# Moving the destination one-hots of the attention scores from ScalarE to VectorE, in 16-bit integers

## The chip, the cores and the metric

The kernel runs on one core of one Trainium2 chip. The metric is the device time of one execution in microseconds (us). TensorE is called PE below, VectorE DVE, ScalarE ACT, GpSimd POOL and SyncE SP, as in the profile.

## The reference

A layer norm and a ReLU over 6250 nodes of 128 features, then one graph layer over 200,000 edges, sorted by destination: two mesh convolutions, then attention in 8 heads of 16, added to the input. What matters here is the attention's score for each edge and its maximum per destination node:

```python
q = (h @ qw + qb).reshape(n, H, HD)
k = (h @ kw + kb).reshape(n, H, HD)
v = (h @ vw + vb).reshape(n, H, HD)
logits = (q[dst] * k[src]).sum(-1) * scale + (edge_attr @ ew + eb)
amax = jax.ops.segment_max(logits, dst, num_segments=n)
pe = jnp.exp(logits - amax[dst])
```

`dst` has 200,000 integers between 0 and 6249, in rising order, far denser at the low nodes than at the high ones.

## The kernel before

The edges are padded to 392 tiles ("supers") of 512 edges. The nodes are cut into 49 blocks of 128, and into 392 windows of 16 nodes. Most of the 512 edges of a tile point to nodes of one block; where they cross a block's edge, the tile has two blocks. A packed word per tile, made in the setup and kept in `ranges`, holds the first and last block and the first and last window of the tile; each engine that needs them reads the word into registers (`span`, L580) and loops over the blocks or windows with `pairs` (L598).

The stages follow each other with a barrier of all engines in between: setup, layer norm, `tab1`, `conv1`, `node1`, `tab2`, `conv2`, `node2`, `tab3`, the attention scores (`logits_pass`), `node_maxima`, `softmax_pass`, `node3`. Only the setup and `logits_pass` are touched.

**In `logits_pass`** `q[dst]` is not gathered. PE multiplies a 0/1 matrix, 128 nodes of a block by 512 edges (the "pick", `lg_pick`, bf16, two halves used in turn), by the block's query rows, which lie in SBUF as three bf16 parts in `dst_parts` (L663, 12 products a pick). To make the pick, SP copies the tile's 512 destinations to all 128 partitions as f32 (L1219, 256 KB, into a part of `acc` that is free in this stage), and ACT computes (dst - node)^2 into `apart` (L644) and then relu(1 - that) (L648), which is 1 where the edge points to the partition's node and 0 elsewhere.

All five engines run the same software pipeline over the tiles, one Python function `body(stage)` each, in which `stage(lag)` is the tile that is `lag` tiles behind. `slots` (L104) writes out four tiles to a loop turn, since the buffers are four deep. Within a tile, the order on each engine is the order of the code:

- SP: load indices (L1216), destinations (L1219), edge features (L1220); store v of tile s-2 (L1224); load digits of tile s-4 (L1229).
- POOL: four gathers of k and v rows for tile s (L1243).
- PE: zero the bank (L1260), the products with the pick of tile s-1 (L663), its edge bias (L1266); the turned logits of tile s-5 (L1274); for tile s-6 the destinations again (L1282) and the logits spread over partitions (L1286).
- ACT: for each pair of windows of tile s-7 two squares `far` (L1306); small copies (L1312, L1317); `by_head` (L1322); then the pick of tile s (L644, L648).
- DVE: product of query and gathered k of tile s-2 (L1357), its sum per head (L1367), a remainder (L1372), the logits (L1375), another remainder (L1380); then for each pair of windows of tile s-7 first the maxima kept of the pair before (L1349) and two masked maxima over all edges (L1391), which read `far`.

ACT writes `far` for a pair only when DVE has used the one before, and DVE waits for it. The helper `hold` (L76) is a wait and a semaphore increment.

**In the setup** DVE turns the destinations into f32 (`rows_f`, L342) and SP stores them as `dst_rows` (L284). Later SP stores the edge features' three bf16 parts nine times, 1568 KB each, as `ea_parts` (L315); that these have landed (`ea_out`) is waited for only at the end of the layer norm (L453). At the end of the setup's block SP waits for `rows_out` and others.

Of the kernel before, what the change touches and what calls it, by code (L numbers as in the profile page):

```python
# [26 lines left out]
I32 = mybir.dt.int32  # L27
ALU = mybir.AluOpType
# [3 lines left out]
P = 128  # L32
# [7 lines left out]
SUPER = TILES * P  # L40
DEPTH = 4
ITERS = -(-N_EDGES // (DEPTH * SUPER))
SUPERS = DEPTH * ITERS
# [6 lines left out]
TAB_P = SUPERS // 4  # L50
# [59 lines left out]
def build(nc, io, out):  # L110
    ctx = ExitStack()
    with ctx:
# [22 lines left out]
        dst_rows = dram("dst_rows", [SUPERS, SUPER])  # L135
        dst_digits = dram("dst_digits", [2, EDGES], BF16)
# [98 lines left out]
        rows_f = st.enter_context(nc.sbuf_tensor("rows_f", [TAB_P, 4, SUPER], F32))  # L235
        ends_f = st.enter_context(nc.sbuf_tensor("ends_f", [TAB_P, 4, 2], F32))
# [13 lines left out]
        with st:  # L250
            iota_done, dst_in, weights_in, step = sem("iota_done"), sem("dst_in"), sem("weights_in"), sem("setup_step")
            digits_out, ranges_out, ranges_in = sem("digits_out"), sem("ranges_out"), sem("ranges_in")
            rows_out, ea_in, ea_cut, ea_left, ea_out = (sem(x) for x in ("rows_out", "ea_in", "ea_cut", "ea_left", "ea_out"))
            w_split, w_out, w_edge_in, x_in = (sem(x) for x in ("w_split", "w_out", "w_edge_in", "x_in"))
            bias_in, bias_split, bias_out = (sem(x) for x in ("bias_in", "bias_split", "bias_out"))
            with nc.Block() as block:
# [9 lines left out]
                def _(sp):  # L266
# [49 lines left out]
                    sp.wait_ge(rows_out, 16)  # L316
# [15 lines left out]
                def _(dve):  # L332
# [31 lines left out]

                    dve.wait_ge(iota_done, 5)
# [268 lines left out]
        def pick_act(act, S, picks, counters, ends, dst, apart, ready):  # L634


            reg, turn = counters

            def body(blk):
                q = value(act, reg, 1)  # L640

                act.wait_ge(*ready)
                hold(act, picks.made, q, S["act_paced"])
                act.activation(apart, dst, ACT.Square, bias=neg_node[:, bass.ds(blk, 1)]).then_inc(picks.apart_made, 1)  # L644

                act.wait_ge(picks.used, q)
                hold(act, picks.apart_made, q, S["act_paced"])
                act.activation(picks.buffer(act, turn), apart, ACT.Relu, bias=one_col[:, 0:1], scale=-1.0).then_inc(picks.made, 1)  # L648
                next_pair(act, reg, turn)
            pairs(act, ends, body)  # L650

# [522 lines left out]
        def logits_pass():  # L1174

            with ExitStack() as st:
# [6 lines left out]
                def deep(name, shape, dt=F32):  # L1183
# [11 lines left out]
                spare = [acc[:, :, :].rearrange("p b c -> p (b c)")[:, n * SUPER:(n + 1) * SUPER] for n in range(DEPTH + 5)]  # L1195
                dst, masked, far, apart = spare[:DEPTH], spare[DEPTH:DEPTH + 2], spare[DEPTH + 2:DEPTH + 4], spare[DEPTH + 4]
                S = edge_sems("lg", ("set", "sp_paced", "pool_paced", "act_paced",
                                     "dve_paced", "dst_again", "query", "prod", "dots", "logits", "first_part", "rest", "second_part", "parts",
                                     "turned", "by_head", "spread", "far", "top", "top_kept", "windows", "topped"),
# [6 lines left out]
                with nc.Block() as block:  # L1206
                    @block.sync
                    def _(sp):
                        sp.wait_ge(S["set"], 1)

                        def body(stage):
                            if stage(0):
                                s, r, k = stage(0)

                                hold(sp, S["rows_in"][r], 16 * TILES * k, S["sp_paced"])
                                sp.dma_start(idx[r][:, :], io["src_idx"][bass.ds(s, 1), :, :].rearrange("a p j -> (a p) j")).then_inc(S["idx_in"][r], 16)  # L1216

                                hold(sp, S["query"], s - (DEPTH - 1), S["sp_paced"])
                                sp.dma_start(dst[r], dst_rows[bass.ds(s, 1), :].to_broadcast([P, SUPER])).then_inc(S["dst_in"][r], 16)  # L1219
                                sp.dma_start(ea[r][0:9 * ED, :], ea_parts[:, bass.ds(s * SUPER, SUPER)]).then_inc(S["ea_in"][r], 16)  # L1220
                            if stage(STORE_V):
                                s, r, k = stage(STORE_V)
                                hold(sp, S["rows_in"][r], 16 * TILES * (k + 1), S["sp_paced"])
                                sp.dma_start(v_edges[bass.ds(s, 1), :, :].rearrange("a p (j c) -> (a p) j c", c=D),  # L1224
                                             rows[r][:, :, D:2 * D]).then_inc(S["v_out"][r], 16)
                            if stage(LOAD_DIGITS):
                                s, r, k = stage(LOAD_DIGITS)
                                hold(sp, S["dst_again"], s - (DEPTH - 1), S["sp_paced"])
                                sp.dma_start(digits[r][:, :], dst_digits[:, bass.ds(s * SUPER, SUPER)]).then_inc(S["digits_in"][r], 16)  # L1229
# [60 lines left out]
                    def _(act):  # L1290
                        seen, picked = counter(act, "lg_seen", 1), picks.counters(act)
                        act.sem_inc(picks.made, 1)

                        def body(stage):
# [28 lines left out]
                            if stage(0):  # L1323
                                s, r, k = stage(0)
                                pick_act(act, S, picks, picked, span("act", s)[0], dst[r], apart, (S["dst_in"][r], 16 * (k + 1)))
# [7 lines left out]
                    def _(dve):  # L1333
                        seen, before = counter(dve, "lg_seen", 1), counter(dve, "lg_before", 0)
# [16 lines left out]
                        def body(stage):  # L1351
# [21 lines left out]
                            if stage(LOGIT):  # L1373
                                dve.wait_ge(S["dots"], s + 1)
                                dve.scalar_tensor_tensor(logits[:, bass.ds(s, 1), :].rearrange("p a c -> p (a c)"), dots[:, :], HD ** -0.5,  # L1375
                                                         edge_bias, ALU.mult, ALU.add).then_inc(S["logits"], 1)
                            if stage(PARTS):
# [3 lines left out]
                            if stage(TOP):  # L1381
# [13 lines left out]
                                pairs(dve, win_ends, couple, 2)  # L1395
                        slots(dve, TOP + 1, body)
# [293 lines left out]
```

## Time and profile before

| | |
|---|---|
| median of 3 runs | 8507.77 us (8500.81 to 8507.99) |
| the profiled execution, its time | 8507.99 us |
| its span, first to last instruction | 8505.9 us |
| busy over the span | PE 72%, DVE 63%, POOL 59%, ACT 54% |
| mean granted clock of PE | 0.824 |
| attention scores, first to last instruction | 4784 to 6990 us |

The page divides the span into stretches, lists the costliest groups of instructions and what ended the idle time before each. Times are us unless a row says ns. "Idle before" is idle time of that engine ahead of the instruction; "<-" names what it waited for, and "issue" means that the profile shows nothing that it waited for: the engine's own queue was computing addresses, counting or branching. A queue's own work has a q behind the engine's name (DVEq). The span lies 2.1 us below the execution's own time.

### The profile page before, as it was taken

What the parts mean: (1) busy time and instruction counts of PE and PEld (TensorE: products, weight loads), DVE (VectorE), ACT (ScalarE), POOL (GpSimd) and SP (SyncE); (2) the same over time, 40 slices, a digit from 0 to 9 for tenths busy, and PEclk for the clock granted to TensorE, in tenths of its full rate; (3) what the DMA queues carried; (4) which work ended last, traced back from release to release, by engine and by line L of the source; (5) the groups of instructions that cost most, each with busy time, mean ns of one, the idle gap of its engine ahead of it and who ended that gap; (6) DMA issues with size and microseconds to landing.
All of it is one profiled execution on the core that took longest, in us unless ns stands there. A gap on an engine that the chain in (4) does not pass through costs nothing. (4 is left out here: it accounts for less than half of the span.)

```text
span 8505.9 us, 252052 instructions
## 1 busy us (share of the span) xinstructions
PE 6158.8 (72%) x44185; PEld 3969.5 (47%) x44285; DVE 5351.6 (63%) x14017; ACT 4605.8 (54%) x7842; POOL 5039.8 (59%) x5122
## 2 busy tenths in 40 slices
PE   2778888888648888888885577777666657777774
PEld 1455555555435555555553433434333324555553
DVE  5666676777666666777776466666666664444445
ACT  3445555555334555555552467777777765555552
POOL 0777777777427777777773377777666533332221
PEclk9899999999869999999997655555555559999996
DMA  4454555555315555445552477777666545554442
GB/s 152 132 133 134 135 135 133 135 135 135 80 54 135 134 134 134 134 134 134 135 133 58 137 215 217 218 211 206 195 187 180 167 125 174 158 154 148 139 138 73
DMA packets 1002205, 1233.71 MB, mean 145 GB/s; under 512 B 305427, under 2 KB 647422, under 8 KB 1000674
## 3 DMA queue, kind: packets, MB, share of 16 engines
q1 hardware_dynamic: 776358, 718.99, 29.3%
q0 software_dynamic: 225792, 514.10, 22.6%
q8 instruction: 20, 0.33, 0.0%
q14 instruction: 35, 0.29, 0.0%
HBM read 1091.01 MB, written 141.49 MB: 145 GB/s over the span
## 5 line engine op out<-in xcount | busy, mean ns | idle before, releaser
L823 POOL DMA_INDIRECT conv_rows<-src_table,conv_idx x3136 | 3106.7, 991 | 955.3 <-issue 916.9
L1243 POOL DMA_INDIRECT lg_rows<-kv_table,lg_idx x1568 | 1482.0, 945 | 797.2 <-issue 598.7
L663 PE MATMUL ps<-dst_parts,lg_pick 128*128 x5268 | 668.3, 304 | 673.4 <-ACT lg_pick L648 665.9
L743 PEld LDWEIGHTS ps<-conv_vals,conv_hot 128*128 128x128 f32 x7024 | 917.4, 191 | 505.6 <-issue 348.3
L887 ACT ACTIVATE conv_sq<-ps 128x512 f32<-128x512 f32 x784 | 468.1, 597 | 1109.2 <-PE ps L853 1001.5
L847 PE MATMUL ps<-conv_rows,ident_b 128*128 128x512 bf16 x2352 | 645.6, 383 | 526.1 <-DMA conv_rows<-src_table,conv_idx 477.7
L743 PE MATMUL ps<-conv_vals,conv_hot 128*128 128x129 f32 x7024 | 939.6, 276 | 108.9 <-DVE acc L729 107.7
L926 DVE TENSOR_REDUCE conv_var<-conv_sq 128x32 f32<-128x512 f32 x784 | 536.8, 685 | 759.6 <-ACT conv_sq L887 734.6
L663 PEld LDWEIGHTS ps<-dst_parts,lg_pick 128*128 x5268 | 522.0, 132 | 1054.6 <-issue 1023.4
L1391 DVE CUSTOM_DVE_ANT_0 acc<-ps,acc 128x512 f32<-128x512 f32 x976 | 635.5, 689 | 551.6 <-ACT acc L1306 491.5
L1501 POOL TENSOR_TENSOR sm_vals<-sm_v,sm_vals 128x512 f32<-128x512 f32 x392 | 415.1, 1059 | 953.5 <-ACT sm_vals L1565 953.5
L648 ACT ACTIVATE conv_pick<-conv_apart,one_col 128x512 f32 x878 | 633.7, 722 | 457.1 <-PE ps L663 302.7
L708 DVE TENSOR_TENSOR conv_hot<-conv_node_row,dst_cols 128x512 f32 (+1 forms) x878 | 605.7, 690 | 387.6 <-PE ps L743 314.8
L1530 PE MATMUL ps<-sm_vals,sm_hot 128*128 128x136 f32 x3512 | 570.3, 309 | 367.7 <-issue 169.0
L1306 ACT ACTIVATE acc<-ps,neg_win 128x512 f32<-128x512 f32 x976 | 622.0, 685 | 382.2 <-issue 329.0
L868 PE MATMUL ps<-conv_y,ident 128*128 128x512 f32 x1568 | 807.1, 596 | 3.6 <-DVE conv_y L956 3.6
L663 PE MATMUL ps<-dst_parts,conv_pick 128*128 x10536 | 767.2, 221 | 8.0 <-issue 3.7
L892 ACT ACTIVATE conv_vals<-ps 128x512 f32<-128x512 f32 x784 | 468.1, 597 | 408.1 <-PE ps L868 407.9
L1530 PEld LDWEIGHTS ps<-sm_vals,sm_hot 128*128 128x128 f32 x3512 | 477.9, 205 | 423.2 <-issue 227.8
L663 PEld LDWEIGHTS ps<-dst_parts,conv_pick 128*128 x10536 | 608.3, 98 | 114.5 <-issue 24.2
L644 ACT ACTIVATE conv_apart<-conv_dst,neg_node 128x512 f32<-128x512 f32 x878 | 628.1, 715 | 40.2 <-DMA conv_dst<-dst_rows 20.1
L956 DVE TENSOR_TENSOR conv_y<-conv_y,conv_gamma 128x512 f32<-128x512 f32 x784 | 545.5, 696 | 15.0
(230 smaller groups left out, 9993.4 us busy)
## 6 DMA issues: line engine op xcount, KB each, us to landing
conv_dst<-dst_rows SPq DMA_DIRECT2D x784, 256.0 KB
acc<-dst_rows SPq DMA_DIRECT2D x392, 256.0 KB
v_edges<-lg_rows SPq DMA_DIRECT2D x392, 256.0 KB
sm_dst<-dst_rows SPq DMA_DIRECT2D x392, 256.0 KB, 3.3
sm_v<-v_edges SPq DMA_DIRECT2D x392, 256.0 KB, 2.6
conv_rows<-src_table,conv_idx POOLq DMA_INDIRECT x3136
conv_ea<-ea_parts SPq DMA_DIRECT2D x784, 36.0 KB
lg_rows<-kv_table,lg_idx POOLq DMA_INDIRECT x1568
```

Of the source, the lines that this page charges most:

```text
L644: act.activation(apart, dst, ACT.Square, bias=neg_node[:, bass.ds(blk, 1)]).then_inc(picks.apart_made, 1)
L648: act.activation(picks.buffer(act, turn), apart, ACT.Relu, bias=one_col[:, 0:1], scale=-1.0).then_inc(picks.made, 1)
L663: last = pe.matmul(to[:, j, :], names, part, start=False, stop=False, skip_group_check=True)
L708: dve.tensor_tensor(hot[:, :, :], node_row[:, bass.ds(blk, 1), :].to_broadcast([P, TILES, P]), dst_cols[:, bass.ds(TILES * s, TILES)].unsq ...
L743: last = pe.matmul(bank(SUMS[g])[:, 0:self.width], self.hot[g][:, j, :], vals[:, j, 0:self.width], start=(j == 0), stop=(j == TILES - 1))
L823: pool.indirect_dma_start(rows[r][:, j, :], None, src_table, bass.IndirectOffsetOnAxis(idx[r][:, j:j + 1], 0)).then_inc(S["rows_in"][r], 16)
L847: last = pe.matmul(bank(MSG[r]).rearrange("p (j c) -> p j c", c=D), ident_b[:, :], rows[r][:, :, p * D:(p + 1) * D], start=(p == 0), stop= ...
L868: pe.matmul(bank(SHIFT[r % 2]).rearrange("p (j c) -> p j c", c=D), ident[:, :], y[r % 2][:, :, :], start=False, stop=True, skip_group_chec ...
L1243: pool.indirect_dma_start(rows[r][:, j, :], None, kv_table, bass.IndirectOffsetOnAxis(idx[r][:, j:j + 1], 0)).then_inc(S["rows_in"][r], 16)
L1306: act.activation(far[h], bank(AGAIN[r % 2]), ACT.Square, bias=neg_win[:, bass.ds(w + h, 1)], scale=PEN).then_inc(S["far"], 1)
L1391: dve.tensor_tensor_reduce(masked[h], bank(SPREAD_TO[r % 2]), far[h], 1.0, NEG, ALU.subtract, ALU.max, top[:, h:h + 1]).then_inc(S["top"], 1)
L1530: last = pe.matmul(bank(SUMS[r % 2])[:, 0:ACC_W], hot[r % 2][:, j, :], vals[r][:, j, :], start=(j == 0), stop=(j == TILES - 1))
```

## The change

The destinations are also stored as 16-bit integers: the setup casts them to `rows_h` on DVE (int32 to int16, 98 x 2048) and SP stores them to `dst_half` behind the `ea_parts` stores; the end of the block waits for that store too. In `logits_pass` SP loads the tile's destinations from `dst_half` (128 KB) into four buffers of their own, and the pick is made by DVE with one comparison of the 16-bit destinations with the partition's node (`pick_dve`), in place of ACT's two operations. It stands on DVE between the logits (L1375) and the second remainder (L1380). At the end of each tile DVE waits for its own picks and counts `picked`, for which SP waits, as well as for `query`, before it refills a destination buffer. The convolutions and the softmax keep ACT's picks.

```diff
@@ setup @@
+        rows_h = st.enter_context(nc.sbuf_tensor("rows_h", [TAB_P, 4 * SUPER], I16))
...
-                    sp.wait_ge(rows_out, 16)
+                    sp.wait_ge(half_made, 1)
+                    sp.dma_start(dst_half.rearrange("(p c) e -> p (c e)", c=4), rows_h[:, :]).then_inc(rows_out, 16)
+                    sp.wait_ge(rows_out, 32)
...
+                    dve.tensor_copy(rows_h[:, :], rows_i[:, :]).then_inc(half_made, 1)
                     dve.wait_ge(iota_done, 5)
@@ beside pick_act @@
+        def pick_dve(dve, S, picks, counters, ends, dst, ready):
+            reg, turn = counters
+            def body(blk):
+                q = value(dve, reg, 1)
+                dve.wait_ge(*ready)
+                hold(dve, picks.used, q, S["dve_paced"])
+                dve.tensor_scalar(picks.buffer(dve, turn), dst, node_of[:, bass.ds(blk, 1)], None, ALU.is_equal).then_inc(picks.made, 1)
+                next_pair(dve, reg, turn)
+            pairs(dve, ends, body)
@@ logits_pass @@
-                spare = [acc[:, :, :].rearrange("p b c -> p (b c)")[:, n * SUPER:(n + 1) * SUPER] for n in range(DEPTH + 5)]
-                dst, masked, far, apart = spare[:DEPTH], spare[DEPTH:DEPTH + 2], spare[DEPTH + 2:DEPTH + 4], spare[DEPTH + 4]
+                spare = [acc[:, :, :].rearrange("p b c -> p (b c)")[:, n * SUPER:(n + 1) * SUPER] for n in range(4)]
+                dst, masked, far = deep("dst", [P, SUPER], I16), spare[:2], spare[2:]
...
@@ SP @@
                                 hold(sp, S["query"], s - (DEPTH - 1), S["sp_paced"])
-                                sp.dma_start(dst[r], dst_rows[bass.ds(s, 1), :].to_broadcast([P, SUPER])).then_inc(S["dst_in"][r], 16)
+                                hold(sp, S["picked"], s - (DEPTH - 1), S["sp_paced"])
+                                sp.dma_start(dst[r][:, :], dst_half[bass.ds(s, 1), :].to_broadcast([P, SUPER])).then_inc(S["dst_in"][r], 16)
@@ ACT @@
-                            if stage(0):
-                                s, r, k = stage(0)
-                                pick_act(act, S, picks, picked, span("act", s)[0], dst[r], apart, (S["dst_in"][r], 16 * (k + 1)))
@@ DVE @@
                                 dve.scalar_tensor_tensor(logits[:, bass.ds(s, 1), :].rearrange("p a c -> p (a c)"), dots[:, :], HD ** -0.5,
                                                          edge_bias, ALU.mult, ALU.add).then_inc(S["logits"], 1)
+                            if stage(0):
+                                s0, r0, k0 = stage(0)
+                                pick_dve(dve, S, picks, picked, span("dve", s0)[0], dst[r0][:, :], (S["dst_in"][r0], 16 * (k0 + 1)))
                             if stage(PARTS):
...
                                 pairs(dve, win_ends, couple, 2)
+                            if stage(0):
+                                hold(dve, picks.made, value(dve, picked[0], 1), S["picked"])
```

## Rows read from the trace of the kernel before

**Rows 1.** Table by stage: stretch, length, busy us, clock, DMA share, GB/s
```profile
4784.00:5600.00 816.00, 584.46 (x3728) 318.02 (x3728) 501.00 (x1559) 562.97 (x1112) 611.13 (x647) 0.50 0.78 215
5600.00:6980.00 1380.00, 911.98 (x5850) 502.05 (x5850) 884.82 (x2824) 995.62 (x1912) 870.84 (x922) 0.50 0.65 182
```

**Rows 2.** The grouped lines of 4784 to 6990 us, costliest first
```profile
L663 PE MATMUL ps<-dst_parts,lg_pick 128*128 x5268 | 668.3, 304 | 673.4 <-ACT lg_pick L648 665.9 <-issue 7.5
L1391 DVE CUSTOM_DVE_ANT_0 acc<-ps,acc 128x512 f32<-128x512 f32 x976 | 635.5, 689 | 551.6 <-ACT acc L1306 491.5 <-issue 23.4 <-DVE tops L1349 21.4
...
L1357 DVE TENSOR_TENSOR lg_prod<-ps,lg_rows 128x512 f32<-128x512 f32 x392 | 269.8, 688 | 114.6 <-DMA lg_rows<-kv_table,lg_idx 97.0 <-issue 16.9
```

**Rows 3.** POOL in order of time: start, duration, what, idle before
```profile
5301.76 0.95 POOL L1243 DMA_INDIRECT lg_rows<-kv_table,lg_idx  x1 [0.30 <-issue]
```

**Rows 4.** DVE in order of time, a tile with one pair of windows
```profile
5300.16 0.69 DVE L1357 TENSOR_TENSOR lg_prod<-ps,lg_rows 128x512 f32<-128x512 f32 x1
...
5301.75 0.19 DVE L1375 SCALAR_TENSOR_TENSOR logits<-lg_dots,ps 128x32 f32 x1
...
5302.27 0.16 DVE L1349 TENSOR_TENSOR tops<-tops,lg_top 128x2 f32 x1 [0.23 <-issue]
5304.02 0.69 DVE L1391 CUSTOM_DVE_ANT_0 acc<-ps,acc 128x512 f32<-128x512 f32 x1 [1.59 <-ACT acc L1306]
...
5305.25 0.69 DVE L1357 TENSOR_TENSOR lg_prod<-ps,lg_rows 128x512 f32<-128x512 f32 x1
```

**Rows 5.** DVE in order of time, a tile with two pairs
```profile
6604.72 0.69 DVE L1391 CUSTOM_DVE_ANT_0 acc<-ps,acc 128x512 f32<-128x512 f32 x1 [0.95 <-ACT acc L1306]
...
6606.18 0.16 DVE L1349 TENSOR_TENSOR tops<-tops,lg_top 128x2 f32 x1
6606.62 0.69 DVE L1391 CUSTOM_DVE_ANT_0 acc<-ps,acc 128x512 f32<-128x512 f32 x1 [0.28 <-PE ps L1286]
```

**Rows 6.** ACT in order of time, around the pick
```profile
5304.69 0.59 ACT L1322 ACTIVATE lg_by_head<-ps 24x512 bf16<-24x512 f32 x1
5305.50 0.72 ACT L644 ACTIVATE acc<-acc,neg_node 128x512 f32<-128x512 f32 x1 [0.22 <-issue]
5306.42 0.72 ACT L648 ACTIVATE lg_pick<-acc,one_col 128x512 f32 x1 [0.20 <-ACT acc L644]
5307.85 0.69 ACT L1306 ACTIVATE acc<-ps,neg_win 128x512 f32<-128x512 f32 x1 [0.70 <-issue]
```

**Rows 7.** Block-range reads by the ACT and DVE queues, min/median/max ns
```profile
L580 ACTq TENSOR_LOAD <-ranges x781: 273/280/947, 4789.8 to 6978.3; - x196
...
L580 DVEq TENSOR_LOAD <-ranges x390: 299/305/768, 4820.3 to 6979.3; - x195
```

**Rows 8.** DVE with a scalar from SBUF, three shapes, min/median/max ns
```profile
L368 DVE TENSOR_SCALAR ident<-iota_row,pid_f x1: 288/288/288, 23.6 to 23.6; 128x128 f32<-128x128 f32 x1
...
L377 DVE TENSOR_SCALAR win_node<-win_node,lane_f x1: 427/427/427, 52.4 to 52.4; 128x393 f32<-128x393 f32 x1
...
L918 DVE TENSOR_SCALAR conv_beta_rows<-conv_beta_parts,ident x2: 256/301/346, 239.6 to 2520.1; 128x128 bf16<-128x128 bf16 x2
```

**Rows 9.** A DVE operation beside a gather, in the first convolution
```profile
L207 DVE TENSOR_SCALAR conv_var<-conv_var x392: 194/196/451, 249.4 to 4550.1; 128x64 f32<-128x64 f32 x196
...
318.52 0.94 POOL L823 DMA_INDIRECT conv_rows<-src_table,conv_idx  x1 [0.30 <-issue]
...
319.04 0.44 DVE L207 TENSOR_SCALAR conv_var<-conv_var 128x64 f32<-128x64 f32 x1
319.15 0.68 DVE L949 TENSOR_TENSOR conv_y<-ps,conv_rstd 128x512 f32<-128x512 f32 x1
```

**Rows 10.** The stores of ea_parts in the setup, and DVE's first LayerNorm operation
```profile
L315 SPq DMA_DIRECT2D ea_parts<-dst_parts x9: 427/1246/1267, 78.3 to 86.7; - x9
...
DMA to landing us min/median/max: 5.3/17.2/27.1
...
88.89 1.09 DVE L425 TENSOR_REDUCE ln_mean<-hidden 128x7 f32 x1 [22.51 <-PEq L256]
```

More of the change, by code:

```diff
@@ L27 @@
 I32 = mybir.dt.int32
+I16 = mybir.dt.int16
 ALU = mybir.AluOpType
@@ L135, in build @@
         dst_rows = dram("dst_rows", [SUPERS, SUPER])
+        dst_half = dram("dst_half", [SUPERS, SUPER], I16)
         dst_digits = dram("dst_digits", [2, EDGES], BF16)
@@ L253, in build @@
             rows_out, ea_in, ea_cut, ea_left, ea_out = (sem(x) for x in ("rows_out", "ea_in", "ea_cut", "ea_left", "ea_out"))
+            half_made = sem("half_made")
             w_split, w_out, w_edge_in, x_in = (sem(x) for x in ("w_split", "w_out", "w_edge_in", "x_in"))
@@ L1193, in logits_pass @@
                 top = b("top", [P, 2])
-                spare = [acc[:, :, :].rearrange("p b c -> p (b c)")[:, n * SUPER:(n + 1) * SUPER] for n in range(DEPTH + 5)]
-                dst, masked, far, apart = spare[:DEPTH], spare[DEPTH:DEPTH + 2], spare[DEPTH + 2:DEPTH + 4], spare[DEPTH + 4]
+                spare = [acc[:, :, :].rearrange("p b c -> p (b c)")[:, n * SUPER:(n + 1) * SUPER] for n in range(4)]
+                dst, masked, far = deep("dst", [P, SUPER], I16), spare[:2], spare[2:]
                 S = edge_sems("lg", ("set", "sp_paced", "pool_paced", "act_paced",
                                      "dve_paced", "dst_again", "query", "prod", "dots", "logits", "first_part", "rest", "second_part", "parts",
-                                     "turned", "by_head", "spread", "far", "top", "top_kept", "windows", "topped"),
+                                     "turned", "by_head", "spread", "far", "top", "top_kept", "windows", "topped", "picked"),
                               ("idx_in", "dst_in", "digits_in", "ea_in", "rows_in", "v_out"))
@@ L1290, in _ @@
                     def _(act):
-                        seen, picked = counter(act, "lg_seen", 1), picks.counters(act)
-                        act.sem_inc(picks.made, 1)
+                        seen = counter(act, "lg_seen", 1)
                         def body(stage):
@@ L1333, in _ @@
                     def _(dve):
-                        seen, before = counter(dve, "lg_seen", 1), counter(dve, "lg_before", 0)
+                        seen, before, picked = counter(dve, "lg_seen", 1), counter(dve, "lg_before", 0), picks.counters(dve)
+                        dve.sem_inc(picks.made, 1)
                         dve.sem_inc(picks.used, 2)
```

## The prediction

> **What bounds the kernel now.** I read the page's slices first, to find the stage that the change touches: the attention scores, 4784 to 6990 us, one quarter of the span. The table by stage [rows 1] says that no engine is full there: of 2196 us ACT is busy 1559, PE 1496, POOL 1482, DVE 1386, and TensorE is granted 0.50 of its clock, the 1.2 GHz level, from end to end. So I went to the grouped lines [rows 2] and asked who waits for whom. POOL runs four gathers for each of 392 tiles of 512 edges, 1568 in all. PE idles 666 us for ACT's pick (L648), DVE idles 491 us for ACT's far (L1306). Those waits name ACT, but they are not all worth the same.
>
> A gather takes 0.94 to 0.95 us and the next starts 0.30 us later [rows 3]: 1.25 us each, 5.0 us a tile, 1960 us for all. Up to 5600 us the stage makes 647 gathers in 816 us (1.26 us each) [rows 1]: there POOL is the bound, and ACT's waits cost nothing. After 5600 us it makes 922 in 1380 us (1.50 each): there POOL idles, because more tiles span two or more pairs of windows, and ACT and DVE work on each pair in turn. The most that the stage could give back is 2196 - 1960, some 235 us less its filling and draining of about 40.
>
> What matters for this change is how much room DVE has, for DVE takes the work. In a tile with one pair of windows [rows 4] DVE goes from L1357 to L1349 in 5302.27 - 5300.16 = 2.11 us; L1349 to the first masked maximum needs 0.44 where nothing is late (6606.18 to 6606.62 [rows 5]); two maxima take 5305.25 - 5304.02 = 1.23. That is 3.78 us with no wait on anybody, 1.90 of it (6604.72 to 6606.62 [rows 5]) for the pair. 976 maxima are 488 pairs. All DVE work of the stage is 392 x 1.88 + 488 x 1.90 = 737 + 927 = 1664 us, so DVE has 2196 - 1664 = 532 us of room. Note that this is more than "busy" says: the 1.88 has gaps in which the queue of DVE computes addresses and counts, and these are as much in the way as arithmetic.
>
> **The change part by part.** *ACT loses* L644 and L648, 0.72 us each [rows 6], for each of 439 picks (5268 products at 12 a pick [rows 2]), and one read of the block range per tile. In a tile that is from L644's start back to L644's own issue gap: 0.22 + 0.72 + 0.20 + 0.72 = 1.86 us [rows 6]. ACT then has under 3 us of work in a one-pair tile and is out of every loop.
>
> *DVE gains* one TENSOR_SCALAR per pick. Its duration: a 4-byte one with a scalar read from SBUF takes 288 ns for 128 columns and 427 for 393 [rows 8], 0.525 ns a column and 221 ns fixed, so 490 ns for 512 columns. The 16-bit one of 128 columns took 256 at the least [rows 8], 35 ns over the fixed part, 0.27 a column: 0.36 us for 512. The new one is 16-bit in and out; I take 0.36, with 0.49 as the upper end.
>
> *DVE gains the issue work around it*, and this is the larger part. The code for a pick reads a packed word from SBUF, cuts out two ends, opens a loop, waits for the transfer and for the free half, and forms two addresses, before the operation can start; behind it come the counters and the branch. On ACT the same code lies between L1322's start and L644's start, 5304.69 to 5305.50, 0.81 us [rows 6]; a read of the word takes DVE 305 ns where it takes ACT 280 [rows 7], so I scale to 0.88 us. On DVE it starts behind L1375 (it stands after that in program order, and L1375 itself waits for L1367), so nothing is left running to cover it: L1375 lasts 0.19. Behind the pick, ACT has 1.43 us from L648 to L1306 [rows 6], 0.72 of it L648, and the rest loop end, tile end and another read; I give the loop end 0.2 us beyond the operation. Per tile: 0.88 + 0.36 + 0.20 = 1.44 us. Bounds: if half of the 0.88 ran under L1375 and L1367, 1.0; with the 0.49 and with a further 0.2 of address work, 1.75. Queued behind the pick on DVE stand L1380 (wanted by PE a tile later) and the whole pair of windows; both come 1.44 later in each tile.
>
> *Second picks*: 439 - 392 = 47, at 0.36 + 0.2, about 28 us. *The wait at the end of the tile* for the pick's own completion, which lets SP refill the buffer: the pick is long done, 0.15 us of queue work, under the last maximum (0.69 us) in three tiles of four and in the open where the loop turns: 98 x 0.15 = 15. *Gaps of issue* ahead of L1357, mostly where the loop turns, are 17 us today [rows 2] and stay.
>
> *DVE beside POOL.* A one-input operation from SBUF to SBUF, such as the new one, can meet a gather. L207 is one: 196 ns, up to 451, and the row at 319.04 lasts 0.44, to 319.48, just when the gather from 318.52 ends at 319.46 [rows 9]. But the operation behind it started at 319.15 as ever: the delay falls on the completion, by 0.26 at most, and PE uses the pick a tile later. I count 0, and 439 x 0.26 = 114 us as the upper end. The Trainium skill ("SBUF — State Buffer", Who interferes with whom) has the pair of ports locked by whichever instruction came first for the whole of that instruction. The row shows a hold of a quarter of the gather's 0.94 us only; by the rule the term would be the one of the fourth rival.
>
> *PE, SP and DMA.* PE gets its pick from another engine, one tile ahead of its use, and works 1496/392 = 3.8 us a tile [rows 1]: hidden. The transfer of dst halves to 128 KB; DMA is at 0.78 and 0.65 of its time [rows 1] and gains. SP's additional wait is for a tile three back: hidden. ACT's far squares run a tile ahead of DVE's maxima, their wait goes.
>
> *Setup.* The cast (98 x 2048, int32 in) lies in DVE's idle time ahead of L372: 0. The new store of dst_half is another matter. SP issues it behind the nine ea_parts stores, and the block ends only when it has landed; today it ends without waiting for them. They are issued up to 86.7 us and land up to 27.1 us after issue [rows 10], the last at about 113.8. Everything on SP's queue lands in turn: median 17.2 though an issue takes 1.2. So dst_half lands at about 115.5 and the LayerNorm, whose first DVE operation now starts at 88.89 [rows 10], starts at 116. The LayerNorm was the cover of the stores; without it they stand in series: +27 us. Bounds 0 (it overtakes) and 30.
>
> *Sum.* DVE in the stage: 1664 + 392 x 1.44 (564) + 28 + 15 + 17 = 2288, plus 12 us in which the first seven tiles, without maxima, go at POOL's pace (7 x (5.0 - 1.88 - 1.44) = 12): 2300, against 2196: +104. POOL's 5.0 us is below the new one-pair tile of 3.78 + 1.44 + 0.1 = 5.3, so DVE bounds all of the stage, first half too. With the setup: 8508 + 104 + 27 = 8639 us. (The profiled run took 8507.99, the median of three is 8507.77; the sum holds for both.)
>
> **Rivals.**
> 1. *DVE becomes the bound* (above), 8639; own range 8565 to 8735: from 1.25 to 1.68 us a tile. For it: the gaps of rows 4 and 6. Against it: the 1.44 is read from another engine.
> 2. *DVE keeps room, ACT's waits really go*: faster. If most of the issue work ran under L1367 and only 0.6 us a tile came on top, a one-pair tile would take POOL's 5.0, a two-pair one 3.78 + 1.90 + 0.6 = 6.3: 296 x 5.0 + 96 x 6.3 + 25 = 2110, -86, with the setup 8449. It decides below 1.44 - 131/392 = 1.11 us a tile. Against it: L1375 is the last thing in front of the pick and lasts 0.19.
> 3. *The stage stays as it is and the setup alone pays*: gains in the two-pair tiles (ACT-bound now) make up for losses in the one-pair ones. 8535.
> 4. *The ports*: each pick also waits for the rest of a gather, which runs 0.945 of 1.25 us: 0.76 x 0.47 x 439 = 157 us on DVE, 8796. The 319.15 row speaks against it.
>
> **How the numbers follow.** Chances 0.74, 0.11, 0.10, 0.05. A kernel like this can be told from no change at about 0.2%, 17 us. Slower: all of 1 and 4 and most of 3, 0.86; same, 0.03 (the rest of 3); faster, 0.11. The range: 8500 takes in rival 3 and a low price per tile, 8735 a high one; rival 2's centre and rival 4 are left out.
>
> **What the changed profile would show.** Right: L1357 to L1357 of a one-pair tile near 5.3 us and flat from start to end, DVE's wait for ACT gone from 491 us to some tens, POOL's gaps longer from the first tile, the pick at 0.36 us starting about 1.1 us behind L1375's start; first LayerNorm operation at 115 or 116 us. Wrong: gathers still 1.25 us apart up to 5600 (then the price per tile is below 1.2), the pick at 0.7 or more (no 16-bit rate), DVE operations behind it late, LayerNorm still at 89.

## The result, and the profile after

The changed kernel takes 8704.15 us (median of 4 runs, 8701.71 to 8711.42), the kernel before 8504.29 beside it (4 runs, 8496.29 to 8507.99). The ratio is 1.0238, with a 95% interval of 1.0220 to 1.0255: slower by 200 us. The forecast was 8639, 131 slower; the time lies in the range of 8500 to 8735.

Line numbers move: L1357 (the product) is now L1376, L1367 (the sum) L1386, L1375 (the logits) L1394, L1349 (the kept maxima) L1368, L1391 (the masked maxima) L1413, L1306 (`far`) L1327, L1243 (the gathers) L1265. DVE's comparison is L669, the read of the tile's word L587.

The first view to read is the product's row, before and after. Its first and last start span 391 tiles.

```profile
L1357 DVE TENSOR_TENSOR lg_prod<-ps,lg_rows x392: 684/687/693, 4793.7 to 6964.3; 128x512 f32<-128x512 f32 x196
```

```profile
L1376 DVE TENSOR_TENSOR lg_prod<-ps,lg_rows x392: 684/685/692, 4823.3 to 7161.1; 128x512 f32<-128x512 f32 x196
```

The first product starts 29.6 us later. From first to last it takes 2337.8 us instead of 2170.6, 167.2 more. Behind the last product nothing changed (8505.9 - 6964.3 = 1541.6 before, 8701.6 - 7161.1 = 1540.5 now). So the loss sits in two places: 30 us before the stage, 167 in it.

**In the stage** the grouped lines of 4800 to 7220 us answer to [rows 2]:

```profile
L1265 POOL DMA_INDIRECT lg_rows<-kv_table,lg_idx x1568 | 1485.7, 948 | 958.5 <-issue 496.0 <-DVE lg_prod L1376 331.6 <-DMA lg_idx<-in_src_idx 130.9
L1413 DVE CUSTOM_DVE_ANT_0 acc<-ps,acc 128x512 f32<-128x512 f32 x976 | 635.4, 688 | 144.6 <-DVE tops L1368 125.1 <-PE ps L1308 16.3 <-ACT acc L1327 2.3
L1327 ACT ACTIVATE acc<-ps,neg_win 128x512 f32<-128x512 f32 x976 | 634.5, 687 | 952.7 <-DVE lg_top L1413 902.3 <-issue 48.5 <-PE ps L1304 2.0
L684 PE MATMUL ps<-dst_parts,lg_pick 128*128 x5268 | 634.4, 308 | 6.0 <-DVE lg_pick L669 4.9
L1376 DVE TENSOR_TENSOR lg_prod<-ps,lg_rows 128x512 f32<-128x512 f32 x392 | 269.3, 687 | 26.1 <-DMA lg_rows<-kv_table,lg_idx 14.6 <-issue 6.7
```

The waits that the change was aimed at are gone: PE's wait for the pick fell from 666 us to 5, DVE's wait for ACT's `far` from 491 to 2. Now ACT waits 902 us for DVE, and POOL 332 us for DVE's product. DVE waits for nearly nobody: it is the bound. The table by stage shows it from the start, in answer to [rows 1] (length, then busy us of PE, PE's weight loads, DVE, ACT, POOL, granted clock, DMA share, GB/s):

```profile
4814.00:5630.00 816.00, 537.17 (x3497) 299.30 (x3498) 532.75 (x1609) 339.70 (x727) 575.01 (x607) 0.50 0.66 178
5630.00:7190.00 1560.00, 922.51 (x6089) 524.18 (x6087) 1048.47 (x3237) 671.73 (x1426) 910.69 (x961) 0.52 0.56 148
```

In the first 816 us POOL now makes 607 gathers (1.34 us each), where it made 647 before. DVE is busy for only 65% of that stretch, although it sets the pace: its queue's work is not counted as busy. To see it, read a one-pair tile in order of time, the answer to [rows 4] (start, duration, what, idle before):

```profile
5325.32 0.69 DVE L1376 TENSOR_TENSOR lg_prod<-ps,lg_rows 128x512 f32<-128x512 f32 x1
...
5326.87 0.19 DVE L1394 SCALAR_TENSOR_TENSOR logits<-lg_dots,ps 128x32 f32 x1
5328.40 0.35 DVE L669 TENSOR_SCALAR lg_pick<-lg_dst,node_of 128x512 int16 x1 [1.34 <-issue]
5328.83 0.19 DVE L1402 TENSOR_TENSOR lg_parts<-lg_rest,lg_parts 128x32 bf16<-128x32 f32 x1
5329.30 0.16 DVE L1368 TENSOR_TENSOR tops<-tops,lg_top 128x2 f32 x1 [0.28 <-issue]
5329.80 0.69 DVE L1413 CUSTOM_DVE_ANT_0 acc<-ps,acc 128x512 f32<-128x512 f32 x1 [0.33 <-DVE tops L1368]
...
5331.17 0.69 DVE L1376 TENSOR_TENSOR lg_prod<-ps,lg_rows 128x512 f32<-128x512 f32 x1
```

This tile takes 5.85 us, with 1.34 us of nothing but queue work ahead of a comparison of 0.35. Its sum over the stage stands in the comparison's own row and the waits under it:

```profile
L669 DVE TENSOR_SCALAR lg_pick<-lg_dst,node_of x439: 352/353/594, 4818.1 to 7151.0; 128x512 int16 x147
its engine sat idle before it (us, times) until:
  issue: 412.7, 436
```

For experiments I use two numbers worked out from all the trace's DVE records of the stage. The *slot* is the mean time from one product's start to the next, of the 294 tiles with one pair of windows and of the 92 with two. The *price* is the slot without the idle time ahead of the product, and without what idle time ahead of a masked maximum goes beyond 0.28 us (which it has even where nothing is late), minus the same of the kernel before (3.81 and 5.69 us): what DVE's own tile has grown by. Second picks and any wait in front of the pick are in it.

| kernel | slot, one pair | slot, two pairs | price, one / two |
|---|---|---|---|
| before | 5.12 | 6.96 | - |
| after | 5.51 | 7.53 | 1.66 / 1.74 |

294 x 0.39 + 92 x 0.57 = 167 us: the slots account for all that the stage lost.

**In the setup**, DVE's first LayerNorm operation, in answer to [rows 10]:

```profile
115.95 1.09 DVE L432 TENSOR_REDUCE ln_mean<-hidden 128x7 f32 x1 [49.77 <-PEq L260]
```

It started at 88.89, so 27.1 us later.

### The profile page after: what moved, and what is told of

Its sections match the earlier page's. It is cut to its first block and busy times, and to the rows that moved or that the text cites. A ratio compares the mean times of both kernels' runs of the same rounds, so it can differ in the third digit from the quotient of the medians.

```text
span 8701.6 us, 251909 instructions
## 1 busy us (share of the span) xinstructions
PE 6115.6 (70%) x44185; PEld 3967.9 (46%) x44285; DVE 5542.8 (64%) x14457; ACT 4053.9 (47%) x6964; POOL 5050.9 (58%) x5122
## 5 line engine op out<-in xcount | busy, mean ns | idle before, releaser
L1265 POOL DMA_INDIRECT lg_rows<-kv_table,lg_idx x1568 | 1485.7, 948 | 958.5 <-issue 496.0
L1327 ACT ACTIVATE acc<-ps,neg_win 128x512 f32<-128x512 f32 x976 | 634.5, 687 | 952.7 <-DVE lg_top L1413 902.3
L1413 DVE CUSTOM_DVE_ANT_0 acc<-ps,acc 128x512 f32<-128x512 f32 x976 | 635.4, 688 | 144.6 <-DVE tops L1368 125.1
L1288 PE MATMUL ps<-w_bias,lg_ea 39*128 39x8 bf16 x1568 | 96.0, 164 | 885.6 <-DVE logits L1394 885.6
L684 PE MATMUL ps<-dst_parts,lg_pick 128*128 x5268 | 634.4, 308 | 6.0 <-DVE lg_pick L669 4.9
```

Source lines behind the costliest of these rows:

```text
L684: last = pe.matmul(to[:, j, :], names, part, start=False, stop=False, skip_group_check=True)
L1265: pool.indirect_dma_start(rows[r][:, j, :], None, kv_table, bass.IndirectOffsetOnAxis(idx[r][:, j:j + 1], 0)).then_inc(S["rows_in"][r], 16)
L1327: act.activation(far[h], bank(AGAIN[r % 2]), ACT.Square, bias=neg_win[:, bass.ds(w + h, 1)], scale=PEN).then_inc(S["far"], 1)
L1413: dve.tensor_tensor_reduce(masked[h], bank(SPREAD_TO[r % 2]), far[h], 1.0, NEG, ALU.subtract, ALU.max, top[:, h:h + 1]).then_inc(S["top"], 1)
```

## The experiments

Ratios are to runs of the kernel before on the same chip, with 95% intervals: 8507.36 us beside experiments 1 to 4; 8502.17 beside 5, 6 and the first try of 8; 8503.38 beside 7, 9 and the second try of 8; 8510.66 beside the third.

**1. The store alone.** The kernel before with the cast and the store of `dst_half` behind the `ea_parts` stores, waited for, and nothing else:

```diff
-                    sp.wait_ge(rows_out, 16)
+                    sp.wait_ge(half_made, 1)
+                    sp.dma_start(dst_half.rearrange("(p c) e -> p (c e)", c=4), rows_h[:, :]).then_inc(rows_out, 16)
+                    sp.wait_ge(rows_out, 32)
...
+                    dve.tensor_copy(rows_h[:, :], rows_i[:, :]).then_inc(half_made, 1)
```

> The kernel before with the setup part of the change alone: the cast to 16 bits and the store of dst_half behind the ea_parts stores, waited for at the end of the block; ACT makes the picks as before. My theory: the first LayerNorm operation of DVE moves from 88.9 to about 116 us and the time from 8504 to 8531 us (+27), the rest unchanged. Rival, the store overtakes the nine ahead of it or its wait is hidden: 8504 to 8508.

8537.08 us, ratio 1.0035 (1.0021 to 1.0049): +30 for a store that nothing reads. Its LayerNorm starts at:

```profile
116.61 1.09 DVE L432 TENSOR_REDUCE ln_mean<-hidden 128x7 f32 x1 [49.75 <-PEq L260]
```

**2. The store early.** The changed kernel with the same two lines moved ahead of SP's later work in the setup, so that the store is issued at 27.9 us instead of 87.9:

```diff
+                    sp.wait_ge(half_made, 1)
+                    sp.dma_start(dst_half..., rows_h[:, :]).then_inc(rows_out, 16)
                     sp.wait_ge(step, 20)
...
-                    sp.wait_ge(half_made, 1)
-                    sp.dma_start(dst_half..., rows_h[:, :]).then_inc(rows_out, 16)
```

> The changed kernel with the store of dst_half issued ahead of the ea_parts stores (behind the digits). My theory: LayerNorm starts at 89 us again, 8704 becomes 8677 us. Rival, the 27 us come from elsewhere: 8700 or more.

8679.28 us, ratio 1.0209 (1.0192 to 1.0226), 25 below the changed kernel, and the LayerNorm is back in its place:

```profile
89.06 1.09 DVE L432 TENSOR_REDUCE ln_mean<-hidden 128x7 f32 x1 [22.50 <-PEq L260]
```

The setup's term is real from both sides, +30 and -25 around the forecast 27. It is the store's place in the queue, not the store. All further kernels are built on this one.

**3. The word read early.** One line: DVE reads the tile's word while the sum (0.69 us) runs, and keeps the ends for the pick, which stays where it is:

```diff
+                            pick_ends = stage(0) and span("dve", stage(0)[0])[0]
                             if stage(REST):
...
-                                pick_dve(dve, S, picks, picked, span("dve", s0)[0], dst[r0][:, :], ...)
+                                pick_dve(dve, S, picks, picked, pick_ends, dst[r0][:, :], ...)
```

> e2 with the read of the pick's packed word moved ahead of the remainder L1391, so that it runs under the sum L1386 (0.69 us) and no longer behind the logits L1394. My theory (DVE bounds every tile by its queue's own work, here 0.1 us of address work and a read of 0.3 to 0.8 us): 0.5 to 0.6 us less in each tile, one-pair tiles 4.85 us of DVE, so POOL's 5.0 bounds them, two-pair tiles 6.8; stage 2363 to about 2155 us, kernel about 8470, under the kernel before. Rival, DVE's operations are late because of the ports that it shares with POOL, or the stage waits for PE or a transfer: 8677, no change.

8493.52 us, ratio 0.9985 (0.9975 to 0.9994): 186 us below experiment 2, 0.47 us a tile, and just below the kernel before. The mechanism is the theory's and the rival is out, but the gain was put too high: about 8470, with 6.8 us for a two-pair tile, which takes 7.02. The pick is as long as ever and its wait for issue has more than halved:

```profile
L669 DVE TENSOR_SCALAR lg_pick<-lg_dst,node_of x439: 352/353/601, 4789.3 to 6935.5; 128x512 int16 x147
its engine sat idle before it (us, times) until:
  issue: 183.2, 437
```

**4. The whole pick early.** The pick itself moves up, between the sum and the remainder:

```diff
+                            if stage(0):
+                                s0, r0, k0 = stage(0)
+                                pick_dve(dve, S, picks, picked, span("dve", s0)[0], dst[r0][:, :], ...)
                             if stage(REST):
...
-                            if stage(0):
-                                s0, r0, k0 = stage(0)
-                                pick_dve(dve, S, picks, picked, span("dve", s0)[0], dst[r0][:, :], ...)
```

> e2 with the whole pick (read, loop, waits, comparison) between the sum L1386 and the remainder L1391. My theory: 0.7 us of the issue work runs under the sum, and the read's longer cases too; a one-pair tile needs 4.6 us of DVE and is bound by POOL at 5.0, a two-pair tile 6.5; stage about 2085 us, kernel about 8400 us (8370 to 8440), below e3. Rival, what counts is the comparison and not its issue: at most 40 us below e2, 8640. Rival, the logits come 0.6 us later in their tile and ACT and PE, which wait for them, pass that on: e4 slower than e3.

8465.85 us, ratio 0.9957 (0.9940 to 0.9973): faster than before, but above the range of 8370 to 8440. The loop's opening is covered too, but new idle time appears: 0.19 us of issue a tile ahead of the logits (L1394), which now follow the pick, and ahead of the pick a wait for a free half of it (PE uses the last one):

```profile
L669 DVE TENSOR_SCALAR lg_pick<-lg_dst,node_of x439: 352/353/579, 4790.4 to 6914.0; 128x512 int16 x147
its engine sat idle before it (us, times) until:
  PE ps L684: 91.8, 216
  issue: 86.7, 213
```

And POOL is the bound again in the first part, at its 1.25 us a gather (627 in 786 us; the kernel before makes 626 there), so nothing more is to be had there:

```profile
4814.00:5600.00 786.00, 564.94 (x3691) 315.40 (x3692) 566.51 (x1720) 359.52 (x780) 594.16 (x627) 0.51 0.71 191
```

**5. The read under the product.** As 4, with the word read one operation earlier, beside the read for the windows, under L1376. Where 4 left 86.7 us of issue this could take most of it:

```diff
+                            pick_ends = stage(0) and span("dve", stage(0)[0])[0]
                             win_ends = stage(TOP) and span("dve", stage(TOP)[0])[1]
```

> e4 with the read of the word further up, under the product L1376, beside the other read, and the comparison right behind the sum L1386. My theory: another 0.3 us less of DVE in each tile, one-pair tiles bound by POOL at 5.0, two-pair tiles 6.5; kernel 8400 to 8440, the fastest. Rival, e4 is already bound by POOL and by PE, which frees the pick's halves (DVE idled 92 us for that): 8455 to 8470. Rival, a second read does not fit under the product (0.69 us) and delays the sum: 8466 or more.

8461.21 us, ratio 0.9951 (0.9937 to 0.9964): not told apart from 4, and above the theory's 8440. The time lies in the first rival's range, and the trace shows what the second one described: the issue ahead of the pick is down to 28.2 us, but the sum now comes late, since two reads don't fit under one product. The profile calls it a wait for the product:

```profile
L1387 DVE TENSOR_REDUCE lg_dots<-lg_prod 128x32 f32<-128x512 f32 x392 | 268.8, 686 | 210.0 <-DVE lg_prod L1376 203.6 <-issue 6.2
```

**6. Comparison in f32.** Experiment 2 with f32 destinations loaded from `dst_rows`, so that the comparison has no 16-bit input:

```diff
-                dst, masked, far = deep("dst", [P, SUPER], I16), spare[:2], spare[2:]
+                dst, masked, far = deep("dst", [P, SUPER]), spare[:2], spare[2:]
...
-                                sp.dma_start(dst[r][:, :], dst_half[...]
+                                sp.dma_start(dst[r][:, :], dst_rows[...]
```

> e2 with the destinations in f32 (from dst_rows, 256 KB a tile), the comparison on DVE as before but with a 4-byte input: what the 16-bit integers alone are worth. By the rows of the kernel before the comparison then takes 0.49 in place of 0.35 us. My theory: 0.43 us of counters and branch run under it, so only some 0.05 us of the 0.14 show: 8679 to 8705. Rival, the comparison's own length is what DVE pays: 439 x 0.14 = 60 us more, 8740. Rival, the doubled transfer delays the pick: DVE waits for lg_dst, over 8740.

8680.31 us, ratio 1.0207 (1.0191 to 1.0223), the same as 2, though each comparison is 133 ns longer:

```profile
L669 DVE TENSOR_SCALAR lg_pick<-lg_dst,node_of x439: 485/486/723, 4789.4 to 7122.3; 128x512 f32 x147
its engine sat idle before it (us, times) until:
  issue: 402.0, 436
```

439 x 0.133 = 58 us would show, had the length counted. It doesn't: the slots are 5.51 and 7.52 us, as in 2 (5.51 and 7.53). From the comparison's start to L1402's start is 0.43 us in 2 and 0.45 here, in the mean. The reading that fits is that the queue meanwhile counts, closes the loop and prepares L1402. A tile of this kernel, to be held against the one of the changed kernel above:

```profile
5328.31 0.49 DVE L669 TENSOR_SCALAR lg_pick<-lg_dst,node_of 128x512 f32 x1 [1.41 <-issue]
5328.75 0.19 DVE L1402 TENSOR_TENSOR lg_parts<-lg_rest,lg_parts 128x32 bf16<-128x32 f32 x1
```

L1402 starts 0.44 us behind the comparison's start, as it does there (5328.40 to 5328.83), although the comparison is still running here.

**7. The other half alone.** 16-bit destinations with the early store, but the pick left on ACT (and no pick on DVE):

```diff
+                            if stage(0):
+                                s, r, k = stage(0)
+                                pick_act(act, S, picks, picked, span("act", s)[0], dst[r][:, :], apart, (S["dst_in"][r], 16 * (k + 1)))
...
-                            if stage(0):
-                                s0, r0, k0 = stage(0)
-                                pick_dve(dve, S, picks, picked, span("dve", s0)[0], dst[r0][:, :], ...)
...
-                            if stage(0):
-                                hold(dve, picks.made, value(dve, picked[0], 1), S["picked"])
```

> The other half of the change alone: the kernel before with 16-bit destinations in buffers of their own (and their early store), the pick still made by ACT with its two operations. It leaves the work of DVE and ACT as it was and halves the transfer. Theory (the loss is all in DVE's added time, the halved transfer is worth nothing): within 0.2% of before, 8488 to 8522. Rival (part of the slowness comes from the new buffers or the 16-bit transfer): 8540 or more. Rival (the halved transfer helps, and the move to DVE hides it): 8480 or less.

8500.02 us, ratio 0.9996 (0.9986 to 1.0005): no change. ACT's two operations take 0.72 us each from 16 bits too. The DMA share falls from 0.78 to 0.71 and gives nothing:

```profile
4814.00:5600.00 786.00, 576.23 (x3664) 312.56 (x3662) 495.86 (x1546) 555.37 (x1101) 593.51 (x628) 0.50 0.71 192
```

**8. A second read of the word.** Three tries to price a bare read in the open by adding one. In the first a second `span` was called and not used, in the second its ends went into registers that nothing reads:

```diff
+                                span("dve", s0)
```

> e2 with the pick's packed word read twice on DVE at the same place, the first time for nothing; no other work added. My theory (queue work behind L1394 lies bare on the path of every tile): a read and its address work, 0.40 to 0.55 us, times 392: 155 to 215 us more, 8835 to 8895. If the long reads (over 0.45 us) come from being the first thing after L1394, the second one takes 0.31 and the sum is at the low end. Rival, the stage waits for something else: 8679.

```diff
+                                keep_span(dve, again, span("dve", s0)[0])
```

> e2_store_early with a second read of the tile's word on DVE ahead of the pick, whose two ends are written into two registers that nothing uses, so that the read stays in the program this time (e5's fell away). It prices a read that stands in the open between L1394 and the pick. Theory (the read is the part of the price that I sized too small: 0.47 us in the mean where 0.305 was taken): 392 x 0.47 = 184 us for the read, with up to 0.1 us a tile more for the cutting out and the two register moves: 8679 + 184 to 223 = 8863 to 8902, and the reads in DVE's queue rise from 701 to about 1050 in the stretch from 4840 to 6900. Rival (the long first read is long because of something that it waits for, so a second one behind it takes the bare 0.305): 8679 + 120 to 160 = 8799 to 8839.

8678.41 us (1.0201, 1.0185 to 1.0217) and 8682.91 us (1.0209, 1.0192 to 1.0226). Both are experiment 2 once more: the row of DVE's reads (L587, 4840 to 7140 us) counts 765 in the second of them, as it does there, so the added read was not in the program. They tested nothing. The third takes the pick's first block from one read and its end from another, so that both are needed:

```diff
-                                pick_dve(dve, S, picks, picked, span("dve", s0)[0], dst[r0]...
+                                pick_dve(dve, S, picks, picked, (span("dve", s0)[0][0], span("dve", s0)[0][1]), dst[r0]...
```

> e2_store_early, with the pick's first block taken from one read of the tile's word and its end from a second read right behind it, so that both reads are needed (the additional reads of e5_read_twice and e8_kept_read fell away when the kernel was compiled). It prices one more read in the open ahead of the pick, with one shift and mask as before. Theory (a read in the open costs what the trace shows for the first one, 0.47 us in the mean): 8679 + 392 x 0.47 = 8863, 8845 to 8885. Rival A (what makes the first read long is over when the second begins, which takes the bare 0.305): 8679 + 120 = 8799, 8780 to 8825. Rival B (two reads overlap in the queue): under 8740.

8838.56 us, ratio 1.0388 (1.0371 to 1.0405), 159 above experiment 2: 0.41 us for one more read, between the theory's 0.47 and rival A's 0.305, and outside the ranges of both. The reads, then the pick:

```profile
L587 DVEq TENSOR_LOAD <-ranges x1089: 299/314/835, 4843.2 to 7135.0; - x182
```

```profile
L669 DVE TENSOR_SCALAR lg_pick<-lg_dst,node_of x439: 352/353/600, 4788.6 to 7275.3; 128x512 int16 x147
its engine sat idle before it (us, times) until:
  issue: 565.7, 438
```

Over the 390 pairs of reads in that trace the first takes 0.47 us in the mean, the second, 0.03 us behind it, 0.32. So a read is not long by nature: the first behind L1394 often is. 0.35 of the 0.41 is explained by this; the other 0.06 a tile isn't.

**9. No wait at the end of the tile.** Experiment 5 without DVE's wait for its own pick and SP's for it (SP's wait for `query` already stands behind PE's use of the pick):

```diff
-                                hold(sp, S["picked"], s - (DEPTH - 1), S["sp_paced"])
...
-                            if stage(0):
-                                hold(dve, picks.made, value(dve, picked[0], 1), S["picked"])
```

> e7_read_under_product without the wait at the end of the tile for DVE's own pick and without SP's wait for it (SP's wait for the query products of the tile three back already stands behind PE's use of the pick). I had put that end of the tile at 15 us, in the open where the loop turns. If so: 8461 - 15 = 8446 or a little less, since the next read of the word starts earlier as well. Rival (it lies wholly under the last masked maximum, or POOL and PE bound that version by now): 8456 to 8466.

8457.30 us, ratio 0.9943 (0.9927 to 0.9960): 4 below experiment 5, less than the two intervals can tell apart, and not the 15 that I had put on it. This doesn't yet price the tile's end in the changed kernel, since POOL's pace bounds the one-pair tiles here. It is the lowest of all medians, 0.6% below the kernel before.

| kernel | slot, one pair | slot, two pairs | price, one / two |
|---|---|---|---|
| 2, store early | 5.51 | 7.53 | 1.67 / 1.75 |
| 3, read early | 5.03 | 7.02 | 1.18 / 1.24 |
| 4, pick early | 4.99 | 6.90 | 1.09 / 1.11 |
| 5, read under product | 4.98 | 6.87 | 1.09 / 1.09 |
| 9, no end wait | 4.98 | 6.82 | 1.08 / 1.09 |
| 8, two reads | 5.91 | 7.90 | 2.08 / 2.12 |

## Why the prediction was right, and where its sizes were not

**The bound.** Right. "DVE becomes the bound" took place, in the stage's first part too: POOL 607 gathers in 816 us, DVE's wait for ACT 2 us instead of 491 (I had said some tens). The deciding step was to count DVE's tile with its issue gaps rather than by busy time; by busy time DVE would still have had 35% to spare.

**The price per tile.** This is the term that was mis-sized. Forecast 1.44 us, with 28 us of second picks (392 x 1.44 + 28) / 392 = 1.51. Measured 1.66 and 1.74, 1.68 in the mean, second picks included. The parts:

- The comparison, forecast 0.36: 0.353, right in length.
- The issue work ahead of it, forecast 0.88, for a start 1.07 us behind L1394's start: over the stage the mean is 1.18, from 1.0 to over 1.5. The cause is the word read. Here is DVE's row now:

```profile
L587 DVEq TENSOR_LOAD <-ranges x768: 298/315/869, 4841.0 to 7136.0; - x192
```

  The median hides what counts. Of the reads behind L1394 in this trace 45% take over 0.45 us, and their mean is 0.464; a read of 0.305 in the same place would have let the pick start at 1.02. Where the read is under the sum (experiment 3) the mean is 0.364. The medians that I scaled by, 305 to 280 ns [rows 7], were not at fault: in the kernel before the means are 0.32 us on both engines. What failed is that the read's length was taken from another place.
- The work behind it: from the comparison's start to L1402's start I had 0.36 + 0.20 = 0.56, and it is 0.43. Experiment 6 shows that the comparison's length is not what is paid there.
- An overlap that the sum left out. In the kernel before, L1380 starts 0.11 us behind L1375's start, while L1375 lasts 0.19; with a pick in between this is lost, 0.08 us a tile:

```profile
5301.75 0.19 DVE L1375 SCALAR_TENSOR_TENSOR logits<-lg_dots,ps 128x32 f32 x1
5301.86 0.18 DVE L1380 TENSOR_TENSOR lg_parts<-lg_rest,lg_parts 128x32 bf16<-128x32 f32 x1
```

  And L1368 starts 0.475 us behind L1402, where L1349 started 0.41 behind L1380: another 0.06, whose cause nothing here shows.
- The second picks, forecast 0.36 + 0.2. In order of time, a tile with two picks:

```profile
6714.02 0.35 DVE L669 TENSOR_SCALAR lg_pick<-lg_dst,node_of 128x512 int16 x1 [0.83 <-issue]
6714.97 0.35 DVE L669 TENSOR_SCALAR lg_pick<-lg_dst,node_of 128x512 int16 x1 [0.59 <-issue]
```

  0.95 us each, some 45 us where I had 28.
- The end of the tile, forecast 15, and the gaps where the loop turns, forecast 17 as before: all idle time ahead of L1376 from the seventh tile on is 13 us in this trace, against 32.

A one-pair tile with one pick so grew by 1.56 us where I had 1.44: 0.11 for the start, 0.08 and 0.06 for what stands behind, less 0.13 for the loop's end. That is 47 us of the 63 between the stage's +104 and +167. The second picks add 17, the last item takes 19 off, and the rest lies in the base of 1664 us and the fill of 12. That the sum came within 65 us is in part luck: two terms were too high where the others were too low.

So a one-pair tile takes 5.51 instead of 5.3, and nearly flat as forecast (5.45 us in the first 600 us of the stage, 5.53 to 5.57 behind). A two-pair tile takes 7.53 where the same sum gives 7.2.

**The setup.** Right: 27 forecast, LayerNorm at 116; 115.95 in the trace, +30 and -25 in experiments 1 and 2. Some 2.5 us of the head's 29.6 lie elsewhere.

**The ports.** The term of 0 is right and rival 4 is refuted: the pick takes 353 ns in the median, at most 594, and the gathers 948 ns in the mean, as they did before (0.94 to 0.95 in [rows 3]). Of the 439 picks 125 start and end while one and the same gather runs, with a median of 353 ns like the rest. The first pair below is one of them. Some picks do end late: 48 that start 0.47 to 0.70 us into a gather all end 0.11 to 0.12 us behind its end, as in the second pair, and 45 more, of which most start just ahead of a gather, take up to 0.42. All 439 together are 7 us longer for it, and by the comparison's length DVE does not pay (experiment 6).

```profile
5328.22 0.95 POOL L1265 DMA_INDIRECT lg_rows<-kv_table,lg_idx  x1 [0.30 <-issue]
5328.40 0.35 DVE L669 TENSOR_SCALAR lg_pick<-lg_dst,node_of 128x512 int16 x1 [1.34 <-issue]
...
4825.47 0.95 POOL L1265 DMA_INDIRECT lg_rows<-kv_table,lg_idx  x1 [0.30 <-issue]
4826.06 0.47 DVE L669 TENSOR_SCALAR lg_pick<-lg_dst,node_of 128x512 int16 x1 [1.08 <-issue]
```

The Trainium skill ("SBUF — State Buffer", Who interferes with whom) has the pair of ports held by one instruction for its whole length; by this rule the first of these picks could not have started before 5329.17, and the trace doesn't agree: what delay there is falls on the completion of some. Experiment 6 shows what the 16-bit form saves: 486 - 353 = 133 ns for 512 columns, 0.26 ns a column, half of the 0.525 that I had for f32 from [rows 8]. The Trainium skill ("VectorE: DVE Perf Modes", Mode 4×_2P) gives a one-source 16-bit operation 4 results a cycle, twice the 2 of its Mode 2×_2P, which f32 can reach; the trace agrees, and it is worth nothing here.

**Rival 2** put the point of no change at 1.11 us a tile with the setup's 27 us in it, so 1.18 without, or 1.25 with the 28 us of second picks, which the measured price holds. Experiment 3 lands at 1.18 and 1.24 us and is 14 us under the kernel before, 0.04 a tile, so the measured point is near 1.23: the break-even is right within 0.05 us. Experiments 4 and 5, at 1.09 to 1.11, are 41 us under it. The same change, with a read that is placed otherwise and a store that is issued earlier, is a gain. Experiment 4 gave 28 us on 3 and not the 70 that I expected, for two reasons. One-pair tiles could only fall from 5.03 to 4.99, which is POOL's pace again. Two-pair tiles are above that pace and still fell only from 7.02 to 6.90, since 0.19 us of issue ahead of L1394 and 0.17 of waits for PE came in.

**What stays open.** Why a word read is so often long when it comes first behind L1394. It goes with the gathers, but not by them alone: in the changed kernel 114 of the 186 reads that start there in the first 0.1 us of a gather take over 0.45 us, and 5 of the 71 that start 0.1 to 0.5 us into one; yet none of the 22 that start under the product in the first 0.1 us of a gather does. Nor is it this place alone: in experiment 3 the other read, under the product, became longer (0.41 us in the mean, 0.35 in the changed kernel). No run here moved the gathers. Nor is it settled what the last 0.06 us of a second read are.

## What to carry to other kernels

An engine's room is its period less its whole chain of work, issue gaps and register reads with it, not less its busy time: here an operation of 0.35 us that needs a word from memory, a loop and two addresses ahead of it costs 1.7. Before such work moves to the engine that will be the bound, see under which long operation its queue work can run; here that placement was worth some 220 us (8679 to 8461), more than the whole change, and the operation's own speed nothing. And a small store put last into a queue that is full of large ones, and waited for, waited here for all of them to land: 27 to 30 us.

## What the runs showed of the hardware

- A read of a 4-byte word into a register by DVE's queue takes 0.30 to 0.31 us at best, up to 0.87 in the changed kernel; the mean goes from 0.32 (the second of two in a row) to 0.46 (first behind a short DVE operation). The median of such a row can mislead: 315 ns in the changed kernel, where the mean of all DVE's reads is 410.
- Opening a loop with register bounds and forming the addresses of one operation takes DVE another 0.6 us: of the 1.18 us from L1394's start to the comparison's, the read starts at 0.12 and lasts 0.46, and 0.60 are left behind it. Experiment 3, without the read there, has 0.59 in all.
- A one-source DVE operation from SBUF to SBUF and a gather on POOL can run at the same time (353 ns in the median for 125 picks within a gather, as for the rest). 48 picks that started 0.47 to 0.70 us into one ended 0.11 to 0.12 us behind its end.
- The idle time that the profile puts down to an engine's own operation before can be queue work: in experiment 5, L1387's 204 us of "wait" for L1376 appeared when a read was put between the two.
- Two reads whose values nothing used were not in the program (experiment 8: 765 reads in the row, as without the addition). Count the rows of the trace before an added cost is taken as measured.
